# A context quantised by the vector engine, and two norms that are centred before their root is applied

**Profile.** How to read it: one execution, slowest core, us unless ns; L and a number is a source line. 1 busy time by engine, 2 the same in 40 slices (tenths; PEclk the granted TensorE clock), 3 DMA queues, 4 the chain that set the end, 5 groups by cost and what they waited for, 6 DMA issues and landing times.

```text
span 144.3 us, 4282 instructions
## 1 busy us (share of the span) xinstructions
PE 122.3 (85%) x1864; PEld 72.5 (50%) x1864; DVE 93.8 (65%) x189; ACT 71.0 (49%) x87; POOL 47.0 (33%) x61
## 2 busy tenths in 40 slices
PE   0029769897898999997879999999899899899992
PEld 0023444344567446666255444965444367446881
DVE  5740676417779976879772377789446749894512
ACT  0369965595257959318941992282402115411120
POOL 3018124259606550952507395000731000002000
PEclk9999965999999699999999999999999999999999
DMA  1899999999999910059930100000010000000102
GB/s 54 316 424 414 404 396 409 409 411 385 422 416 384 376 44 0 5 198 425 427 125 5 73 2 0 5 5 5 0 69 6 0 5 5 0 5 9 64 5 73
DMA packets 7093, 24.44 MB, mean 169 GB/s; under 512 B 1185, under 2 KB 1441, under 8 KB 5154
## 3 DMA queue, kind: packets, MB, share of 16 engines
q1 hardware_dynamic: 6928, 24.16, 42.7%
q10 hardware_dynamic: 146, 0.01, 0.1%
HBM read 23.11 MB, written 1.05 MB: 167 GB/s over the span
## 4 chain that ended last, share of the span: by engine, by line
PE 55%; ACT 18%; DVE 11%; POOL 8%; issue 7%; DVEq 0%; ACTq 0%; POOLq 0%
PE ps_b L1042 18%; PE ps_a L1042 11%; ACT cu L422 8%; PE ps_att L1111 4%; POOL cbf L336 4%; PE ps_att L1173 3%; ACT v_diag L440 3%; PE ps_att L1145 2%; PE ps L982 2%; DVE stats L581 2%; PE ps_t L1023 2%; PE ps_att L1122 2%; PE ps_t L1010 1%; PE ps_t L999 1%; PE ps L1097 1%
## 5 line engine op out<-in xcount | busy, mean ns | idle before, releaser
L422 ACT ACTIVATE cu<-raw,sc_in,sc_recip 128x2048 uint8<-128x2048 f32 x15 | 30.9, 2088 | 4.4 <-DMA raw<-in_ctx_dram 4.3
L336 POOL TENSOR_SCALAR cbf<-cu 128x2048 bf16<-128x2048 uint8 x14 | 26.6, 1900 | 19.7 <-ACT cu L422 17.8
L324 POOL TENSOR_SCALAR var_eps<-mean_var 128x1 f32<-128x1 f32 x12 | 2.7, 222 | 56.3 <-DVE mean_var L583 56.2
L440 ACT COPY v_diag<-vT 32x512 f32<-32x512 f32 x16 | 10.1, 632 | 2.4 <-DVE vT L704 2.1
L1111 PE MATMUL ps_att<-kT,qT 16*32 16x32 f32 x1024 | 10.6, 195 | 0.7 <-issue 0.7
L447 ACT ACTIVATE probs<-probs 128x512 f32<-128x512 f32 x8 | 5.0, 628 | 11.7 <-DVE probs L712 11.7
L1111 PEld LDWEIGHTS ps_att<-kT,qT 16*32 16x32 f32 x1024 | 9.7, 106 | 1.6 <-issue 1.4
L982 PEld LDWEIGHTS ps<-q1T,cbf 128*128 128x128 bf16 x256 | 7.4, 96 | 5.6 <-issue 2.1
L959 PE MATMUL ps_t<-ident_bf,q 128*128 128x128 bf16 x12 | 1.4, 249 | 10.0 <-DVE q L606 10.0
L982 PE MATMUL ps<-q1T,cbf 128*128 128x33 bf16 x256 | 7.8, 178 | 2.3 <-DVE cbf L624 1.2
L581 DVE BATCH_NORM_STATS2 stats<-x_sb 128x6 f32<-128x512 f32 x12 | 8.2, 687 | 1.9 <-DMA x_sb<-in_x_dram 0.9
(11 more groups left out here) (135 smaller groups left out, 227.7 us busy)
## 6 DMA issues: line engine op xcount, KB each, us to landing
raw<-in_ctx_dram SPq DMA_DIRECT2D x15, 1024.0 KB, 10.8
raw<-in_ctx_dram SPq DMA_DIRECT2D x2, 512.0 KB, 11.9
wq<-in_L_attn_wq_dram SPq DMA_DIRECT2D x1, 1024.0 KB, 14.2
wk<-in_L_attn_wk_dram SPq DMA_DIRECT2D x1, 1024.0 KB, 12.5
wv<-in_L_attn_wv_dram SPq DMA_DIRECT2D x1, 1024.0 KB, 19.1
wa<-in_L_ffn_A_w_dram SPq DMA_DIRECT2D x1, 1024.0 KB, 13.5
wb<-in_L_ffn_B_w_dram SPq DMA_DIRECT2D x1, 1024.0 KB, 15.6
out_dram<-x_sb SPq DMA_DIRECT2D x3, 256.0 KB, 2.0
```

Of the source, the lines that this page charges most:

```text
L336: nc.gpsimd.tensor_scalar(cbf[:, n % BF_SLOTS, :, :], cu8[:, n % U8_SLOTS, :], -CENTER, 1.0, ALU.add, ALU.mult).then_inc(sem_ctx_bf_pool, 1)
L422: nc.scalar.activation(cu8[:, n % U8_SLOTS, :], raw[:, n % RAW_SLOTS, :], ACT.Identity, bias=sc_in[:, 3:4], scale=sc_recip[:, 2:3]).then_i ...
L440: nc.scalar.copy(v_diag[rows, :, g, 0:HD], vT[rows, :, :])\
```

**Starting point.**

| | before |
|---|---|
| time, median of 2 runs | 148.46 us (147.17 to 149.75) |
| the profiled execution's own time | 146.1 us |
| its span in the trace | 144.3 us |
| PE busy | 122.3 us (85%) |
| DVE busy | 93.8 us (65%) |
| ACT busy | 71.0 us (49%) |
| POOL busy | 47.0 us (33%) |
| chain that ended last | PE 55%, ACT 18%, DVE 11%, POOL 8%, issue 7% |

**Task.**

```python
x = x + matmul(fake_quant(layernorm(x)), fake_quant(ctx))     # 8-bit grids, product in float
h = layernorm(x)
q, k, v = h @ wq.T + bq, h @ wk.T + bk, h @ wv.T + bv          # 32 heads of 16
s = einsum("bshd,bstd->bsht", q, k) / 4                        # per token s: head h against head t
x = x + einsum("bsht,bstd->bshd", softmax(s), v)
h = layernorm(x)
top 16 of 64 experts by (h @ Wq_w.T) @ keys.T, softmax of their scores -> gate
x = x + ((h @ A_w.T) * gate) @ B_w.T * 2
```

**Modification.** Context 2 is loaded in two halves and quantised by DVE. ACT quantises contexts 0, 1 and 3 of tile 0, and copies the transposed `h2` of tile 0, in halves, ahead of the second tile's quantising and context 4. `h2` of tile 0 and `h3` of tile 3 are only centred; the root is multiplied in behind the projections (turned to the tokens' order by a small matmul), and in the router scores and the gate's reciprocal. DVE adds the first epsilon, finishes the first product before the statistics of tile 1, and PE transposes `y1` in halves. PE's transposes of the second quantised tile stand behind the first projection. The fillers (`keep_busy`) read other tiles. The loops over tiles in the lists are written out in the diff; where only that is changed it is cut here.

```diff
-        q1_banks = [ps_t0, ps_b, ps_t0, ps_t0]
+        q1_banks = [ps_t0, ps_t0, ps_t0, ps_t0]
...
         vector_centres = (2, 3)
+        eps_by_vector = ((0, 0),)
+
+        def quantised(n):
+
+            if n == BPT - 2:
+                return (sem_ctx_u8_vector, 2)
+            return (sem_ctx_u8, n + 1 - (n > BPT - 2))
...
                 if n >= RAW_SLOTS:
-                    sp.wait_ge(sem_ctx_u8, n - RAW_SLOTS + 1)
+                    sp.wait_ge(*quantised(n - RAW_SLOTS))
+                if n == BPT - 2:
+                    sp.dma_start(raw[:, n, 0:HALF], ctx_dram[n, :, 0:HALF]).then_inc(sem_vector_half_in, 16)
+                    sp.dma_start(raw[:, n, HALF:], ctx_dram[n, :, HALF:]).then_inc(ctx_in[n], 16)
+                    return
...
             def rsqrt(norm, t, mean_sem, eps_sem, rstd_sem):
 
-                pool.wait_ge(mean_sem, t + 1)
-                nc.gpsimd.tensor_scalar(var_eps[:, norm, t:t + 1], mean_var[:, norm, t, 1:2], LN_EPS, None,
-                                        ALU.add).then_inc(eps_sem, 1)
+                if (norm, t) not in eps_by_vector:
+                    pool.wait_ge(mean_sem, t + 1)
+                    nc.gpsimd.tensor_scalar(var_eps[:, norm, t:t + 1], mean_var[:, norm, t, 1:2], LN_EPS, None,
+                                            ALU.add).then_inc(eps_sem, 1)
                 pool.wait_ge(eps_sem, t + 1)
                 nc.gpsimd.tensor_tensor(rstd[:, norm, t:t + 1], var_eps[:, norm, t:t + 1], minus_half[:, :],
                                         ALU.pow).then_inc(rstd_sem, 1)
...
+            def copy_first_h2T():
+
+                for half in range(2):
+                    act.wait_ge((sem_h2_half_transposed, sem_h2_transposed)[half], 1)
+                    chunks = slice(KC // 2 * half, KC // 2 * (half + 1))
+                    nc.scalar.copy(h2T[:, chunks, :], ps_t[1 - half][:, D // 2 * half:D // 2 * (half + 1)])\
+                        .then_inc((sem_h2T_half, sem_h2T_ready)[half], 1)
...
             quantise_x(0)
-            for n in range(BPT):
-                quantise_ctx(n)
-            for i in range(3):
-                copy_bias(i)
+            quantise_ctx(0)
+            quantise_ctx(1)
+            quantise_ctx(3)
+            copy_bias(0)
+            copy_bias(1)
+            copy_bias(2)
             shift_x(0)
+            copy_first_h2T()
             quantise_x(1)
-            quantise_ctx(BPT)
-            copy_h2T(0)
+            quantise_ctx(4)
             copy_q1T(1)
             shift_x(1)
-            for n in range(BPT + 1, 2 * BPT):
-                quantise_ctx(n)
+            quantise_ctx(5)
+            quantise_ctx(6)
...
@@ -581,6 +625,11 @@
                 nc.vector.bn_stats(stats[:, norm, t, :], src).then_inc(stats_sem, 1)
                 dve.wait_ge(stats_sem, t + 1)
                 nc.vector.bn_aggr(mean_var[:, norm, t, :], stats[:, norm, t, :]).then_inc(mean_sem, 1)
+
+            def add_eps(norm, t, mean_sem, eps_sem):
+                dve.wait_ge(mean_sem, t + 1)
+                nc.vector.tensor_scalar(var_eps[:, norm, t:t + 1], mean_var[:, norm, t, 1:2], LN_EPS, None,
+                                        ALU.add).then_inc(eps_sem, 1)
...
+            def quantise_ctx(n):
+
+                dve.wait_ge(sem_recip, 1)
+                for half in range(2):
+                    part = slice(HALF * half, HALF * (half + 1))
+                    dve.wait_ge((sem_vector_half_in, ctx_in[n])[half], 16)
+                    nc.vector.tensor_scalar(cu8[:, n, part], raw[:, n, part], sc_recip[:, 2:3], sc_in[:, 3:4],
+                                            ALU.mult, ALU.add).then_inc(sem_ctx_u8_vector, 1)
...
-                dve.wait_ge(sem_ctx_u8, n + 1)
+                dve.wait_ge(*quantised(n))
...
+            def center_h2(t):
+
+                dve.wait_ge(sem_ln2_mean, t + 1)
+                nc.vector.tensor_scalar(h2[:, :], x_sb[:, t, :], mean_var[:, 1, t, 0:1], None,
+                                        ALU.subtract).then_inc(sem_h2_ready, 1)
+
+            def turn_identity():
+
+                dve.wait_ge(sem_identity, 1)
+                nc.vector.tensor_copy(turned[:, :].rearrange("p (b a c) -> p b a c", b=BPT, a=BPT),
+                                      view(ident[:, :], 0, [[Q // BPT, BPT], [Q, BPT], [1, Q // BPT]])).then_inc(sem_turned, 1)
+
+            def copy_first_rstd():
+
+                dve.wait_ge(sem_rstd_turned, 1)
+                nc.vector.tensor_copy(first_rstd[:, :], ps_t1[:, D - 1:D]).then_inc(sem_first_rstd, 1)
+
+            def add_bias(dst, product, i, t, done):
+
+                if t == 0:
+                    dve.wait_ge(sem_first_rstd, 1)
+                    nc.vector.scalar_tensor_tensor(out=dst, in0=product, scalar=first_rstd[:, 0:1], in1=biases[:, i, :],
+                                                   op0=ALU.mult, op1=ALU.add).then_inc(done, 1)
+                else:
+                    nc.vector.tensor_tensor(dst, product, biases[:, i, :], ALU.add).then_inc(done, 1)
...
+                add_bias(q_sb[:, 0:D], product_bank(0, t)[:, :], 0, t, sem_q_biased)
...
+            def center_h3(t):
+
+                dve.wait_ge(sem_ln3_mean, t + 1)
+                nc.vector.tensor_scalar(h3[:, :], x_sb[:, t, :], mean_var[:, 2, t, 0:1], None,
+                                        ALU.subtract).then_inc(sem_h3_ready, 1)
...
-                nc.vector.tensor_copy(r_scores[:, 0, :], ps1[:, 1, RS:RS + E]).then_inc(sem_r_copied, 1)
+                if t == TILES - 1:
+                    dve.wait_ge(sem_ln3_rstd, t + 1)
+                    nc.vector.tensor_scalar(r_scores[:, 0, :], ps1[:, 1, RS:RS + E], rstd[:, 2, t:t + 1], None,
+                                            ALU.mult).then_inc(sem_r_copied, 1)
+                else:
+                    nc.vector.tensor_copy(r_scores[:, 0, :], ps1[:, 1, RS:RS + E]).then_inc(sem_r_copied, 1)
...
+                if t == TILES - 1:
+                    dve.wait_ge(sem_gate_recip, t + 1)
+                    nc.vector.tensor_tensor(gate_recip[:, :], gate_recip[:, :], rstd[:, 2, t:t + 1],
+                                            ALU.mult).then_inc(sem_gate_recip, 1)
...
-                dve.wait_ge(sem_gate_recip, t + 1)
+                dve.wait_ge(sem_gate_recip, t + 2)
...
             scalars()
             dve.wait_ge(sem_x_in, 16)
             norm_stats(x_sb[:, 0, :], 0, 0, sem_ln1_stats, sem_ln1_mean)
+            add_eps(0, 0, sem_ln1_mean, sem_ln1_eps)
             norm_1(0)
             center_q1(0)
             row_sum_term(0)
             copy_q1T(0)
+            turn_identity()
+            quantise_ctx(2)
             center_ctx(2)
             center_ctx(3)
+            finish_product(0)
             dve.wait_ge(sem_x1_in, 16)
             norm_stats(x_sb[:, 1, :], 0, 1, sem_ln1_stats, sem_ln1_mean)
-            finish_product(0)
-            norm_1(1)
             residual_1(0)
             norm_2_stats(0)
+            center_h2(0)
+            norm_1(1)
             center_q1(1)
-            norm_2(0)
             row_sum_term(1)
+            copy_first_rstd()
...
             norm_stats(x_sb[:, t, :], 2, t, sem_ln3_stats, sem_ln3_mean)
             dve.wait_ge(sem_h3_transposed, 2 * t)
-            norm_apply(h3[:, :], x_sb[:, t, :], 2, t, sem_ln3_rstd, sem_h3_ready)
+            center_h3(t)
             residual_3(t - 1)
             choose_experts(t)
             gates(t)
...
                     pe.wait_ge(sem_identity_bf, 1)
                 if t == 1:
-                    pe.wait_ge(sem_bias_spread, 2)
+                    pe.wait_ge(sem_h2T_ready, 1)
...
             def transpose_y1(t):
-                pe.wait_ge(sem_y1_ready, 2 * (t + 1))
+                pe.wait_ge(sem_y1_ready, 2 * t + 1)
                 if t == 0:
                     pe.wait_ge(sem_identity, 1)
                     pe.wait_ge(sem_q1T_ready, 1)
@@ -996,6 +1105,8 @@
                 if t == 3:
                     pe.wait_ge(sem_h3T_ready, 2 * (t - 2) + 1)
                 for c in range(KC):
+                    if c == KC // 2:
+                        pe.wait_ge(sem_y1_ready, 2 * (t + 1))
                     last = nc.tensor.transpose(ps_t0[:, c * P:(c + 1) * P], y1T[:, c, :], ident[:, :])
                 last.then_inc(sem_y1_transposed, 1)
...
                 for c in range(KC):
-                    last = nc.tensor.transpose(view(ps_t1[:, :], c * P, [[Q // BPT, BPT], [Q, BPT], [1, Q // BPT]]),
+                    bank = ps_t0 if t == 0 and c >= KC // 2 else ps_t1
+                    last = nc.tensor.transpose(view(bank[:, :], c * P, [[Q // BPT, BPT], [Q, BPT], [1, Q // BPT]]),
                                                h2[:, c * P:(c + 1) * P], ident[:, :])
+                    if t == 0 and c == KC // 2 - 1:
+                        last.then_inc(sem_h2_half_transposed, 1)
                 last.then_inc(sem_h2_transposed, 1)
...
             def project_q(t, chunks=range(KC)):
```

(173 more changed lines are left out.)

**Effect.** The kernel now needs 3.8% more time.

| | before | after |
|---|---|---|
| time, median | 147.39 us (144.71 to 149.75, 10 runs) | 151.04 us (150.44 to 152.32, 11 runs) |
| profiled span | 144.3 us | 148.9 us |
| PE busy | 122.3 us | 123.2 us |
| DVE busy | 93.8 us | 98.6 us |
| ACT busy | 71.0 us | 69.0 us |

The change makes the kernel slower: ratio 1.038, 95% interval 1.032 to 1.044. The spans differ by 4.6 us.

A forecast was written before the change was run, and what follows sets the result against it. PE bounds most of the kernel, but here tile 0's quantising, then fillers, then tile 1's contexts. Terms summed to 1.7 us slower, 150.1 us, at half clock, or about 147.4 us otherwise; held nearly equal: 148.8 us, range 145.6 to 151.2 us.

The forecast's parts named there:

- The gap ahead of tile 0's last product closes: At the start: DVE taking one context removes ACT's two microseconds, closing PE's 1.2 us gap before the product at 18.20 us.
- the half microsecond that transposing in halves was to save: At the start, ahead of the fillers: transposing in halves saves about 0.5 us more.
- The first projection starts near 25.0 instead of 27.4 us: Behind the fillers: copies in halves and the other transposes moved let the first projection start near 25.0 us, not 27.4.
- Then it is given back: Tile 1's contexts: context 4 behind the `h2` copies, context 5 near 30.2 us, PE's context 6 wait ending plus 1.7 us.
- From there PE runs without slack: After PE's wait for context 6, ending near 38.2 us: PE has no slack, so the sum is 1.7 us slower.
- Two cases of the fillers: Fillers ahead of the first projection: at half clock 150.1 us; with the clock kept up about 147.4 us; held nearly equal.
- The second case: Shorter gaps may keep the clock up: fillers take 2.6 us, context 5 starts 0.9 us earlier, total about 147.4 us.
- Nothing gained at the end: At the end: the last transposes stand behind ten filler pieces ending at 132.02 us, whatever the root does.
- The strongest way to the slower side: Tile 1 onward: the late context pushes later waits for contexts as well, about 151.8 us; chance of slower 0.16.
- slower case: Fillers at the half clock they have today: the sum is 1.7 us slower, 150.1 us.
- The forecast of no change: Whole kernel: no change beyond 2%, 148.8 us; chances faster 0.19, same 0.65, slower 0.16.

**Why the prediction was wrong.**

The prediction was no change, 148.8 us; measured were 151.04 us, 3.8% slower by the ratio. **The main cause: context 5 of tile 1 is quantised 2.5 us later (30.87 us instead of 28.36). ACT has context 4 ahead of it, which earlier ran under the fillers, and then the copy and the shift of the second tile, and that copy waits until PE is through with the first projection. PE's wait for the context after that ends 2.5 us later, and the matmuls behind that wait run at 1.2 GHz (granted clock 0.50), which costs 2.1 us more.** With context 5 alone moved ahead of that copy the wait ended at 36.59 us instead of 39.01 and the kernel took 146.87 us, 0.8% above the kernel before; some 1.6 us of that gain are a later low stretch of the clock that did not come in the profiled execution, for a reason that stays open. With fillers (matmuls whose results nobody uses) alone in PE's waits, so that the clock stayed at 2.4 GHz while the contexts stayed late, it took 148.39 us, 1.6% above. With both the wait ended at 36.43 us, the matmuls behind it ran at 2.4 GHz, and the kernel took 147.04 us, 0.5% above.

Point by point:

- *The gap ahead of tile 0's last product closes, 1.2 us, since DVE takes a context off ACT.* Wrong; the product started at 18.58 us instead of 18.20. (From that product to the fillers it is 1.97 us instead of 2.64, about the half microsecond that transposing in halves was to save; no run shows the halves alone.) The two halves took DVE 1.90 and 2.37 us. POOL was bringing contexts 0 and 1 to bf16 at the same time, and each half ended 0.54 and 0.53 us behind the end of a POOL instruction (13.56 against 13.02 us, 15.85 against 15.32). The Trainium skill, SBUF — State Buffer, Who interferes with whom, says that a `tensor_scalar` of DVE that uses its second pair of SBUF ports and an instruction of POOL exclude each other for the whole of an instruction. The ends here fit that; that this instruction takes the second pair is not shown by itself. With the context given back to ACT, POOL's two instructions took 3.88 us together instead of 4.19, the product started at 18.39 us and the kernel took 150.28 us, so this miss alone is worth little.
- *The first projection starts near 25.0 instead of 27.4 us.* Nearly: 25.67 us. The 1.7 us earned there were lost within 14 us, as the products that follow wait for contexts and not for the projection.
- *Then it is given back: context 5 is quantised later, and PE's wait for context 6 ends 1.7 us later.* The mechanism was right and the term too small: 2.52 us, as the whole start came 0.7 us later than forecast.
- *From there PE runs without slack; a lower clock is counted for the fillers at 20 us and nowhere else.* This is the step that failed: what the longer wait on PE does to the clock behind it was put at nothing. PE was busy for 0.56 of the 4 us from 34 to 38 us (2.85 before), the granted clock was 0.50 from 38 to 42 us, and the half projection of `v` (four matmuls) took 3.76 us instead of 1.98. With the scores behind it (1.60 us instead of 1.29) that makes the 2.1 us. The wait had grown at both ends, as PE also came to the products of tile 1 earlier (33.05 us instead of 34.38); with context 5 in time the clock fell there all the same (0.66, and 3.48 us for the half projection). So part of this cost hangs on the earlier first projection, which the prediction counted as a gain alone. The Trainium skill, TensorE: Matmul & The Clock Gate, HAM oscillation — how this bites in real kernels, tells of a kernel whose matmuls start at half clock after each wait for data; the trace agrees for the wait ahead of the half projection, and not for every wait, as the product with context 5, which had waited too, ran at a granted clock of 1.00.
- *Two cases of the fillers, half clock (150.1 us) and full clock (147.4 us), held nearly equal.* The fillers took 4.44 us, between the 5.2 and the 2.6 us of the two cases. The second case does not follow from the prediction's own terms: context 5 was to start only 0.9 us earlier there, at some 29.3 us, which is still 0.9 us behind the 28.36 us of before. The late contexts are on the path in both cases, and the second gives about 149.2 us, slower and not faster. The middle of the two hid this.
- *Nothing gained at the end.* Right: `h3` was ready at 135.57 us and the transposes stood behind fillers until 136.74 us.
- *The strongest way to the slower side, 151.8 us, by later waits for contexts.* The time came near; the way was another. Behind 45 us no wait of PE for a context grew, and the distance to the kernel before stayed between 4.3 and 4.9 us.

The range, 145.6 to 151.2 us, held the time, but partly by luck: it was laid around 148.46 us, the median of two runs, while the profiled execution of the kernel before had taken 146.1 us. The loss of its slower case was 1.7 us, and the spans differ by 4.6 us. The forecast of no change did not hold.

**What to carry to other kernels.**

When a piece of work moves behind another in one engine's list, follow that list to the next thing that a busier engine waits for: here the first projection came 1.7 us earlier and the contexts behind it 2.5 us later, and moving one line of ACT's list took 2.4 us of that back. Look also at an engine that comes to its wait earlier than before: that makes the wait longer though nothing is late. Price a longer wait on PE twice, once as the wait and once as the matmuls behind it at half clock; filling the wait with matmuls tells the two apart. Before a part of POOL's or ACT's work goes to DVE, look at what POOL runs at that moment, and take the duration that DVE shows beside it.

**What the runs showed of the hardware.**

One stretch of low granted clock costs 1.3 to 1.9 us here in the projection that it meets: a half one took 3.48 to 3.76 us instead of 1.98, a whole one 4.96 to 5.56 us instead of 3.70. The number of such stretches after 30 us, in the profiled executions, was one in the kernel before and two in the kernel after; with context 5 moved ahead it was one, with the fillers none, and with both one. Moving one line of ACT's list kept the nearer stretch, and another some 10 us further on did not come. And DVE's quantising of 128 x 1024 values took 1.90 and 2.37 us beside POOL, and ended 0.54 and 0.53 us behind the end of POOL's instruction.
